# The value chain of an attention and feed-forward kernel moved one slot later and split over two slots

### What is the reference?

```python
def _L0_attn_ref(x, w_qkv, w_fc, b_fc, gamma, beta):
    qkv = jnp.einsum('bsd,ed->bse', x, w_qkv)
    q, k, v = jnp.split(qkv, 3, axis=-1)
    att = jax.nn.softmax(jnp.einsum('bqd,bkd->bqk', q, k) * scaling, axis=-1)
    y = jnp.einsum('bqk,bvd->bqd', att, v)
    y = jnp.einsum('bqd,ed->bqe', y, w_fc) + b_fc
    h = x + y
    mu = jnp.mean(h, axis=-1, keepdims=True)
    var = jnp.var(h, axis=-1, keepdims=True)
    return (h - mu) * jax.lax.rsqrt(var + LN_EPS) * gamma + beta
...
def _L0_ffn_ref(x, w1, conv_w, conv_b, w2):
    h = bit_linear(x, w1)
    h = depthwise_conv1d(h.transpose(0, 2, 1), conv_w, conv_b)
    h = h.transpose(0, 2, 1)
    h = jax.nn.silu(h)
    return bit_linear(h, w2)

x = L0_attn_x
x = _layernorm(x + _L0_attn_ref(x, ...), axis=-1)
x = _layernorm(x + _L0_ffn_ref(x, ...), axis=-1)
```

### What does the change do?

In the TensorE program the first product moves from the end of slot two into slot three, between its scores and its queries. The column transposes move to the head of slot four, the second product stands behind the scores of slot four, and the row broadcast behind its queries. VectorE copies the first row in slot three and the columns, the second row and `yb` in slot four, the columns ahead of that slot's row maximum. The work is the same in kind and number.

```diff
--- before.py
+++ after.py
@@ -752,12 +752,41 @@
                                           start=(dc == 0), stop=(dc == DC - 1))
                     mm.then_inc(done, 1)
 
+            def value_columns():
+                t.wait_ge(vrow_ev, 2)
+                for dc in range(DC):
+                    mm = t.matmul(psy[2][:, 2 * dc:2 * dc + 2],
+                                  wt[0:2, dc * 128:(dc + 1) * 128], identf[0:2, 0:2],
+                                  start=True, stop=True)
+                mm.then_inc(vt_mm, 1)
+
+            def value_rows_out():
+                t.wait_ge(frow_ev, 2)
+                for k in range(4):
+                    si, h = k // 2, k % 2
+                    if k >= 2:
+                        t.wait_ge(yb_ev, k - 1)
+                    t.matmul(psy[2 + h][:], _ap(identf, si, [[128, 2], [0, 128]]),
+                             wt[0:2, D + h * DH:D + (h + 1) * DH],
+                             start=True, stop=True).then_inc(yb_mm, 1)
+
             for j in range(NTK + LAG + 3):
+                if j == 4:
+                    value_columns()
                 if j < NTK:
                     scores(j)
+                    if j == 3:
+                        t.wait_ge(xs_v, 8)
+                        t.wait_ge(xs_a, 8)
+                        vec_rows(xs, 8, v_mm)
+                    if j == 4:
+                        t.wait_ge(vcol_ev, 1)
+                        vec_rows(vcol, 12, fr_mm)
                     if j // 4 + 1 < 8:
                         g_group(j // 4 + 1, 2 * (j % 4))
                         g_group(j // 4 + 1, 2 * (j % 4) + 1)
+                    if j == 4:
+                        value_rows_out()
                 if j == NTK - 3:
                     f1_rows(0)
                 if 0 <= j - LAG - 3 < NTK:
@@ -766,27 +795,6 @@
                     f1_unit(0, c)
                 if j >= NTK - 1 and sum_chunks(j):
                     weight_sums(sum_chunks(j)[0], sum_chunks(j)[-1] + 1)
-                if j == 2:
-                    t.wait_ge(xs_v, 8)
-                    t.wait_ge(xs_a, 8)
-                    vec_rows(xs, 8, v_mm)
-                if j == 3:
-                    t.wait_ge(vrow_ev, 2)
-                    for dc in range(DC):
-                        mm = t.matmul(psy[2][:, 2 * dc:2 * dc + 2],
-                                      wt[0:2, dc * 128:(dc + 1) * 128], identf[0:2, 0:2],
-                                      start=True, stop=True)
-                    mm.then_inc(vt_mm, 1)
-                    t.wait_ge(vcol_ev, 1)
-                    vec_rows(vcol, 12, fr_mm)
-                    t.wait_ge(frow_ev, 2)
-                    for k in range(4):
-                        si, h = k // 2, k % 2
-                        if k >= 2:
-                            t.wait_ge(yb_ev, k - 1)
-                        t.matmul(psy[2 + h][:], _ap(identf, si, [[128, 2], [0, 128]]),
-                                 wt[0:2, D + h * DH:D + (h + 1) * DH],
-                                 start=True, stop=True).then_inc(yb_mm, 1)
                 if j == JM:
                     t.wait_ge(xqT_ev, 2 * (JM - LAG - 2))
                     t.wait_ge(tot_ev, 1)
@@ -1057,18 +1065,19 @@
             token_sums(0)
             for j in range(NTK + LAG + 3):
                 p = j - LAG
+                if j == 4:
+                    v.wait_ge(vt_mm, 1)
+                    v.tensor_copy(out=vcol[:], in_=psy[2][:, 0:2 * DC]).then_inc(vcol_ev, 1)
                 if j < NTK:
                     row_max(j)
                 if j == 1:
                     token_sums(1)
-                if j == 2:
+                if j == 3:
                     v.wait_ge(v_mm, 4)
                     for h in range(2):
                         v.tensor_copy(out=wt[0:2, h * DH:(h + 1) * DH], in_=psy[2 + h][0:2, :]
                                       ).then_inc(vrow_ev, 1)
-                if j == 3:
-                    v.wait_ge(vt_mm, 1)
-                    v.tensor_copy(out=vcol[:], in_=psy[2][:, 0:2 * DC]).then_inc(vcol_ev, 1)
+                if j == 4:
                     v.wait_ge(fr_mm, 4)
                     for h in range(2):
                         v.tensor_copy(out=wt[0:2, D + h * DH:D + (h + 1) * DH],
```

### What did one profiled run look like?

The page is one execution under the profiler, slowest core; times in us unless marked ns, Lnnn a source line. Parts: engine busy times, 40 slices in busy tenths (PEclk is TensorE's granted clock), DMA queues, the critical chain, the costliest instruction groups (busy, mean ns, idle before and its releaser), DMA issues.

```text
span 1613.6 us, 22984 instructions; the slowest of 8 cores (1602.6 to 1613.6 us)
## 1 busy us (share of the span) xinstructions
PE 1397.1 (87%) x6731; PEld 674.3 (42%) x6830; DVE 1275.2 (79%) x1582; ACT 1081.2 (67%) x1532; POOL 287.4 (18%) x577
## 2 busy tenths in 40 slices
PE   1788988988786666669999999989999999999987
PEld 0332333433343344434444444446744444444443
DVE  0351399878898889888998988988988988988951
ACT  0451178768888777757768767857867867866752
POOL 3000033334333342200100100100201100110021
PEclk9998899999999887789999999999999999999999
DMA  9986478856667864330111111111111120100111
GB/s 154 210 226 210 133 234 257 265 153 196 203 218 238 242 180 136 77 86 1 40 46 53 53 34 53 53 42 44 54 34 53 53 59 27 53 27 27 53 53 66
DMA packets 65837, 177.35 MB, mean 110 GB/s; under 512 B 4752, under 2 KB 29488, under 8 KB 61616
## 3 DMA queue, kind: packets, MB, share of 16 engines
q1 hardware_dynamic: 39984, 138.11, 28.1%
q0 software_dynamic: 4480, 12.58, 4.9%
q10 hardware_dynamic: 21248, 25.17, 4.4%
HBM read 146.47 MB, written 41.96 MB: 117 GB/s over the span
## 4 chain that ended last, share of the span: by engine, by line
PE 60%; DVE 13%; issue 9%; ACT 7%; DMA 4%; DVEq 3%; POOLq 3%; POOL 0%; ACTq 0%; SPq 0%
PE psy L620 23%; PE psc L595 22%; PE psc L709 7%; PE psy L694 2%; DVE hb L942 2%; PE psy L750 2%; PE psy L720 2%; DMA wks<-wk 2%; DVE hb L935 2%; DVEq L904 1%; DMA sta<-w1T 1%; DVE wt L892 1%; DVE ub L930 1%; DVE xt L894 1%; DVE rb L1027 1%
## 5 line engine op out<-in xcount | busy, mean ns | idle before, releaser
L595 PE MATMUL psc<-xqF,tw 128*128 128x512 bf16 (+1 forms) x2502 | 483.5, 347 | 50.3 <-DVE ub L930 46.6
L620 PE MATMUL psy<-tw,hq 128*128 128x512 fp8e4 x2048 | 470.2, 382 | 0.8 <-ACT hq L1333 0.8
L595 PEld LDWEIGHTS psc<-xqF,tw 128*128 128x128 fp8e4 x2560 | 256.4, 101 | 269.6 <-issue 62.0
L620 PEld LDWEIGHTS psy<-tw,hq 128*128 128x128 f16 x2048 | 201.6, 98 | 240.3 <-issue 9.7
L709 PE MATMUL psc<-xT,GT 128*128 128x512 bf16 x992 | 240.5, 403 | 64.6 <-ACT junk L1204 36.6
L1284 ACT ACTIVATE hb<-ub,cbcol,cws 128x512 f32<-128x512 f32 x256 | 197.2, 805 | 8.6 <-ACT ub L1262 0.4
L930 DVE TENSOR_TENSOR ub<-psc,f1bc 128x1024 f32<-128x1024 f32 (+1 forms) x160 | 161.5, 1010 | 48.9 <-PE psc L595 43.6
L1297 ACT ACTIVATE hb<-hb 128x1024 f32<-128x1024 f32 x120 | 126.6, 1055 | 102.6 <-DVE hb L942 102.0
L942 DVE SCALAR_TENSOR_TENSOR hb<-ub,cws,hb 128x512 f32<-128x512 f32 x256 | 183.1, 747 | 3.3
L709 PEld LDWEIGHTS psc<-xT,GT 128*128 128x128 bf16 x1024 | 103.0, 103 | 195.8 <-issue 94.6
L935 DVE SCALAR_TENSOR_TENSOR hb<-ub,cws,hb 128x512 f32<-128x512 f32 x256 | 182.4, 745 | 0.0
(11 more groups left out here) (118 smaller groups left out, 1341.1 us busy)
## 6 DMA issues: line engine op xcount, KB each, us to landing
sta<-w1T SPq DMA_DIRECT2D x24, 1024.0 KB, 7.5
sta<-w2T SPq DMA_DIRECT2D x24, 1024.0 KB, 8.1
xt<-x_tm SPq DMA_DIRECT2D x32, 512.0 KB, 5.8
x1s<-wt ACTq DMA_DIRECT2D x32, 512.0 KB, 4.2
rb<-x1s SPq DMA_DIRECT2D x32, 512.0 KB, 3.6
y<-rb SPq DMA_DIRECT2D x32, 512.0 KB, 2.6
xT<-x_fm POOLq DMA_DIRECT2D x16, 512.0 KB, 54.3
stb<-w1T SPq DMA_DIRECT2D x8, 1024.0 KB, 11.3
```

Of the source, the lines that this page charges most:

```text
L595: mm = t.matmul(psp[n % 2][:, a * 512:a * 512 + w], tw1[:, dc * H + c * 128:dc * H + c * 128 + 128], xqF[:, base:base + w], start=(dc == 0 ...
L620: return t.matmul(bank[:], hq[:, c * TT + sq * 128:c * TT + sq * 128 + 128], tw2[:, c * D + h * DH:c * D + (h + 1) * DH], start=False, sto ...
```

### How long did it take before?

| what | value |
|---|---|
| time, median of 3 runs (lowest to highest) | 1748.17 us (1617.05 to 1770.68) |
| the profiled execution's own time | 1615.16 us |
| its span, slowest core (all cores) | 1613.6 us (1602.6 to 1613.6) |
| PE busy | 1397.1 us, 87% |
| DVE busy | 1275.2 us, 79% |
| ACT busy | 1081.2 us, 67% |
| mean granted TensorE clock, all cores | 0.951 to 0.955 |

### Did it help?

About level: a run takes 0.4% less time than it did.

| | before | after |
|---|---|---|
| time, median of 7 runs (lowest) | 1618.16 us (1616.08) | 1610.89 us (1609.37) |
| profiled execution, its own time | 1615.16 us | 1611.02 us |
| span of the slowest core | 1613.6 us (core 2) | 1609.5 us (core 1) |

The ratio is 0.996 with a 95% interval of [0.9949, 0.9971]. Of 1618 us that is 6.5 us, between 4.7 and 8.3. A few disturbed executions (up to 1770.68 us before), in which some cores got a lower clock, count in the medians and are left out of the ratios. The profiles are of core 2 before and core 1 after, so rows are compared as distances from the end of slot two on the same core, not by their clock time.

What follows compares the result with a forecast made beforehand. TensorE was taken to set the pace from slot two to five, VectorE afterwards. Scores five come 9.6 us earlier, 1.3 us go back, leaving 8.3 us; 7 us of 1615.16 us were counted, giving 1608 us, range 1601 to 1619.

Steps and rivals of the forecast that it cites:

- the wait for weights: TensorE after slot two: the 8.73 us idle for staged value weights shrinks to 4.7 us, waiting for slot two's exponentials.
- the first half of the first product: First quarter pair of value products on TensorE: 8.82 us before, forecast at 7.03 us.
- the two hidden copies: TensorE's waits of 0.54 us for the copied column and 1.94 us for the copied row disappear behind other products.
- The scores moved into the first gap: Scores of slot three, put into TensorE's idle time after slot two: forecast to take 7.07 us, ending at 130.5.
- The broadcast: Row broadcast on TensorE, placed after slot four's queries: forecast to take 6.96 us, ending at 181.9.
- The slow scores behind the broadcast: Scores of slot five, now after the row broadcast: 8.41 us instead of 7.07, giving back 1.3 us.
- The later stages should only shift: Stages after the changed slots: no work is added, so they should merely move in time.
- a loss of about 1 us: Some of the 8.3 us lead may be lost where loads or exponentials hold a slot, so 7 us counted.
- the warned way to a slower kernel: After 200 us: absolute-sum weight loads start about a microsecond later, denser work lowers the clock; 1624 us.

### Why was the prediction right?

The prediction was a gain of 7 us, to 1608 us with 1601 to 1619 as range, made of a lead in four slots of the attention stage that the later stages only carry. The measured ratio was 0.996 [0.9949, 0.9971], 6.5 us, and the median 1610.89 us. The total came out; how it is made up did not, and part of the agreement is luck.

**The main cause.** The gain comes from the second half of the move: the column transposes now stand ahead of the scores of slot four, the second product behind them, and the row broadcast behind the queries. With this half alone (the first product left at the end of slot two, its 8.64 us wait for the weights back) the kernel took 0.9961 [0.9948, 0.9974] of the time before. With the first half alone it took 1.0004 [0.9995, 1.0013]. The second half removes 0.54 us and 1.94 us of waiting for two VectorE copies, because TensorE has scores or queries to run meanwhile, and one wait of 0.52 us for exponentials; alone it brings one new wait of 0.82 us, for projected queries, on core 1. The row broadcast, alone with this half, starts at full clock and takes 4.01 us on every core, where it had taken 4.6 to 7.0 us. Together this half gave a lead of 5.1 us, mean of the cores, at slot five (5.5 us at slot six on core 1). The time from slot five to the end was another 2.2 us shorter in the profile, together with less time at half clock, which is 2 x (1 - granted clock) x the length of a stretch (39.7 us against 43.5 from slot five to slot thirty-one).

**How the lead is made up: wrong.** The forecast took 5.8 us from the first half (the wait for weights from 8.73 to 4.7 us, the first half of the first product from 8.82 to 7.03 us) and 2.5 us from the two hidden copies. Timed alone, the first half gave a mean lead of 2.3 us at slot six and nothing at the end, and the second half gave 5.1 us.
- The scores moved into the first gap were entered with 7.07 us. They took 9.32 us on core 1 (9.1 to 9.5 on all), because TensorE was still idle for 4.89 us in front of them and the granted clock fell to 0.50. I had named that wait (4.7 us) and not its price. The gap moved its slow clock from the product to the scores, and the 1.8 us counted for a faster product was not gained. The Trainium skill, "TensorE: Matmul & The Clock Gate", section "HAM oscillation — how this bites in real kernels", describes this for a wait for loads: the next group of matmuls starts cold. The rows agree, behind a wait for exponentials here, with 9.32 us.
- The broadcast was entered with its old 6.96 us, that of one core. Over the cores it had taken 5.7 us on average and took 5.0 after (5.01 on core 1).
- The first product ran at 7.03 us per half, as forecast, against 9.10 us for its first half before.

**The sum of the lead: close by luck.** I forecast scores five 9.6 us earlier and 1.3 us given back behind them, 8.3 us. Core 1 showed 10.5 us (192.78 - 119.53 before, 183.67 - 120.94 after) and 2.35 us given back (9.42 instead of 7.07), so 8.2 us: the scores' 2.25 us and the broadcast's 1.95 us nearly cancelled. The mean of the cores was 6.7 us, and two cores gained only 3.8 and 3.5 us, as their wait for the weights and their broadcast had been shorter.

**The slow scores behind the broadcast: right, and shown.** With the broadcast put ahead of the queries, the queries took 6.42 us instead of 3.63 on core 1 and the scores 7.07 us again. The slow clock falls on what follows the broadcast.

**"The later stages should only shift": wrong in detail.** With only the first product moved, TensorE reached slot six 3.8 us earlier on core 1 (2.2 us at slot five as the mean of the cores), and the whole run gained nothing. With the whole change a mean lead of 6.6 us at slot five went with 2.2 us more from there to the end. Leaving one eighth of the second product out of the kernel with only the first product moved saved 1.7 us of work and 6 to 7 us of time; the same cut in the kernel before gained 2.1 us at slot five and 2.0 us in the mean span of the cores (0.8 us by the ratio, with an interval from 1.1 us lost to 2.9 us gained). Leaving out half of it in the changed kernel (6.9 us) saved 7.3 us. So one large and one small lead carried, and two small ones did not. In the mean span of the cores, the 2.2 us of the first half became a loss of 0.8 us, and the 2.6 us which the cut then added at slot five became a gain of 6.4 us.

I had allowed for a loss of about 1 us and gave loads or exponentials as its reason. The loads do show up. From slot five to slot thirty-one VectorE waited 7.5 us for staged weights after the whole change and 4.3 us before, and this stretch took 1.8 us longer at no more time at half clock (42.7 us against 43.5). With only the first product moved it was 2.8 us longer, with 47.8 us at half clock and 5.9 us of such waits. Waits of the same length (3.28 us in front of the scores of slot seventeen, on two cores of one run) leave TensorE at full clock on one core (7.07 us) and lower it on another (8.75 us), and the time from slot five to the end differs between cores of one program in steps of about 3 us, from 1409.5 to 1416.4 us.

**What stays open.** That a shift of a microsecond or two changes how often later gaps cost the clock, and how long VectorE waits for a load, fits all the runs; it is argued, not shown, to be the whole of what the first half lost. No run held the clock or the loads fixed and moved only the start. Why the first half's order falls on the dear side (154.8 us at half clock over the whole span, against 150.7 us before) was not isolated. Nor was it settled whether the first half adds anything to the second: at slot five it adds 1.5 us on average and makes the cores equal (71.0 to 71.4 us from slot two, where the second half alone has 71.1 to 74.3 us), but 0.996 and 0.9961 of the time cannot be told apart.

Of the warned way to a slower kernel one part did not come: denser work did not draw a lower clock, as the time at half clock fell from 150.7 to 143.7 us. The other part, later slots held up by weight loads, is there in small, with the 3.3 us of longer waits above.

### What carries over to other kernels?

When a serial chain of small products and copies sits in the order of the engine that sets the pace, put the engine's other work between a product and the copy it waits for; here that was worth 0.39% in time, all of the gain that could be measured. When a gap on TensorE is filled only in part, charge the group behind what is left of it with the clock as well: 4.89 us of idle cost another 2.2 us, as much as the 8.9 us gap had cost. A term read from one core should be looked up on all of them: the same broadcast took 4.6 us on one core and 7.0 us on another. A local gain of two or three microseconds on such a path should be given at the end with an uncertainty larger than itself, and the parts of a change should be timed alone before the credit is given.

### What did the runs show that I had not expected?

- A gap of 3.28 us on TensorE left the scores behind it at 7.07 us on one core and at 8.75 us on another of the same run.
- The time from slot five to the end differs by up to 7 us between cores that run the same program (1409.5 to 1416.4 us in the kernel after), in steps of about 3 us.
- Taking 1.7 us of work out in front of slot five changed the time from a ratio of 1.0004 to 0.9961 in one order of the same work, and from 1 to 0.9995 [0.9982, 1.0007] in another.
- The row broadcast, eight instructions, took 4.6 to 7.0 us behind one and the same wait of 1.9 us, by core, and 4.0 to 5.3 us where it stood behind queries.
- A change in slots three and four raised VectorE's waits for weights in the stretch up to slot thirty-one from 4.3 to 7.5 us.
